# Attention in steps of 256 queries by two key tiles, two steps per array switch, with the FFN residual formed from x times rstd

**Profile.** How to read it: one execution, slowest core, us unless ns; L and a number is a source line. 1 busy time by engine, 2 the same in 40 slices (tenths; PEclk the granted TensorE clock), 3 DMA queues, 4 the chain that set the end, 5 groups by cost and what they waited for, 6 DMA issues and landing times.

```text
span 632.0 us, 18806 instructions; the slowest of 8 cores (626.6 to 632.0 us)
## 1 busy us (share of the span) xinstructions
PE 586.3 (93%) x6656; PEld 333.2 (53%) x6656; DVE 367.3 (58%) x798; ACT 530.3 (84%) x602; POOL 29.9 (5%) x50
## 2 busy tenths in 40 slices
PE   1879999999999999999999999989998999899984
PEld 0346555666555556665547655545555545555541
DVE  0435455655688888223574275756468544778666
ACT  0325799999999999999977779999999999899964
POOL 5000100000010000000100000011001000010100
PEclk9989999999999999999999999999999999999998
DMA  7999901101331111002300000034002330234507
GB/s 121 174 231 318 248 12 36 24 29 36 68 85 36 34 36 18 2 3 35 51 2 2 2 2 3 2 69 101 36 35 69 54 82 34 60 85 96 133 37 200
DMA packets 12617, 42.67 MB, mean 68 GB/s; under 512 B 1776, under 2 KB 1904, under 8 KB 11632
## 3 DMA queue, kind: packets, MB, share of 16 engines
q0 software_dynamic: 6480, 27.27, 21.7%
q1 hardware_dynamic: 6048, 14.20, 6.6%
HBM read 43.56 MB, written 8.39 MB: 82 GB/s over the span
## 4 chain that ended last, share of the span: by engine, by line
PE 75%; DVE 6%; ACT 6%; DMA 6%; issue 5%; POOL 1%; DVEq 0%; ACTq 0%; POOLq 0%; SPq 0%
PE ps_sc L540 20%; PE ps_j L494 18%; PE ps_pv L569 17%; PE ps_j L504 9%; PE ps_j L523 7%; ACT PT L621 5%; DMA wq<-wqg 3%; DMA tab_s<-tab 2%; PE ps_sc L552 2%; DVE on_s L749 1%; PE ps_j L514 1%; DMA xr<-bfrep 1%; DVE bn L786 1%; DVE bn L787 1%; ACT yqT L602 1%
## 5 line engine op out<-in xcount | busy, mean ns | idle before, releaser
L621 ACT ACTIVATE PT<-ps_sc 128x1024 bf16<-128x1024 f32 x512 | 500.4, 1024 | 54.3 <-PE ps_sc L540 40.7
L569 PEld LDWEIGHTS ps_pv<-va,PT 128*128 128x128 bf16 x4096 | 186.9, 97 | 76.6 <-issue 10.6
L569 PE MATMUL ps_pv<-va,PT 128*128 128x65 bf16 x4096 | 203.6, 193 | 3.9 <-DVE on_s L749 3.3
L540 PE MATMUL ps_sc<-qT,kT 64*128 64x512 bf16 x896 | 174.5, 386 | 6.9 <-ACT PT L621 3.1
L494 PE MATMUL ps_j<-xT,wk 128*128 128x512 bf16 x256 | 78.5, 398 | 15.9 <-DMA xT<-xTc 14.9
L494 PE MATMUL ps_j<-xT,wq 128*128 128x512 bf16 x256 | 81.5, 392 | 0.3 <-DMA wq<-wqg 0.3
L504 PE MATMUL ps_j<-wv,xT 128*128 128x256 bf16 x512 | 74.8, 275 | 0.5 <-DMA wv<-wvg 0.5
L523 PE MATMUL ps_j<-wfq,yqT 128*128 128x512 bf16 x240 | 72.1, 383 | 2.3 <-DVE raw L679 1.2
L540 PEld LDWEIGHTS ps_sc<-qT,kT 64*128 64x128 bf16 x896 | 43.7, 92 | 38.9 <-issue 17.2
L691 DVE TENSOR_TENSOR va<-ps_j,bv_s 128x512 bf16<-128x512 f32 x32 | 22.1, 693 | 60.2 <-PE ps_j L504 42.4
L504 PEld LDWEIGHTS ps_j<-wv,xT 128*128 128x128 bf16 x512 | 41.3, 98 | 28.8 <-issue 25.2
(11 more groups left out here) (66 smaller groups left out, 315.8 us busy)
## 6 DMA issues: line engine op xcount, KB each, us to landing
xr<-x POOLq DMA_DIRECT2D x4, 2048.0 KB, 55.8
xr<-bfrep POOLq DMA_DIRECT2D x16, 512.0 KB, 5.7
out<-zf SPq DMA_DIRECT2D x15, 512.0 KB, 3.1
wst<-wfh SPq DMA_DIRECT2D x16, 256.0 KB, 2.8
xT<-xTc POOLq DMA_DIRECT2D x3, 1024.0 KB, 31.7
wk<-wkg POOLq DMA_DIRECT2D x8, 256.0 KB, 5.4
wq<-wqg POOLq DMA_DIRECT2D x8, 256.0 KB, 9.5
wv<-wvg POOLq DMA_DIRECT2D x4, 512.0 KB, 8.6
```

The costliest lines, as they stand in the source:

```text
L540: i = e.matmul(ps_sc[:, n % 2, half * 512:(half + 1) * 512], kT[r0:r0 + 64, g % 2, hp, kt * 128:(kt + 1) * 128], qT[r0:r0 + 64, q_block(2 ...
L569: i = e.matmul(ps_pv[:, half, t * 65:t * 65 + 65], PT[:, n % 4, half * 512 + t * 128:half * 512 + (t + 1) * 128], va[:, g % 2, kt, h * 65: ...
L621: e.activation(PT[:, n % 4, :], ps_sc[:, n % 2, :], AF.Exp, bias=SHIFT, scale=0.125).then_inc(exp_done, 1)
```

**Timings so far.**

| what | value |
|---|---|
| time, median of 3 (lowest, highest) | 633.49 us (632.84, 660.52) |
| profiled execution: span of its slowest core (its own time) | 632.0 us |
| PE busy | 586.3 us (93%) |
| PE weight loads | 333.2 us (53%) |
| ScalarE busy | 530.3 us (84%), of which 512 exponentials 500.4 |
| VectorE busy | 367.3 us (58%) |
| ScalarE idle before exponentials | 54.3 us, 40.7 of it released by score matmuls |
| granted TensorE clock of the slowest core | 0.994 |
| chain that ended last | PE 75%, DVE 6%, ACT 6%, DMA 6%, issue 5% |

**Reference program.**

```python
xq = (x @ wq_w.T + wq_b).reshape(bs, seq_len, H, HD)      # xk, xv alike
xq = _apply_rope(xq, cos, sin)                            # xk alike
scores = jnp.einsum('bhqd,bhkd->bhqk', q, k) / np.sqrt(HD)
attn = jax.nn.softmax(scores.astype(jnp.float32), axis=-1)
out = jnp.einsum('bhqk,bhkd->bhqd', attn, v)
...
x = _layernorm(x + attention(x), axis=-1)
x_mat = quantize_e4m3(x2d, SCALE).astype(jnp.float16)
w_mat = quantize_e4m3(weight, SCALE).astype(jnp.float16)
out2d = (x_mat @ w_mat.T).astype(jnp.float32) * (SCALE * SCALE) + bias
x = _layernorm(x + out2d, axis=-1)
```

**Change tried.**

- Steps: 256 queries by two key tiles, so 64 blocks of 8 steps, one head pair each. The exponential keeps its 128 x 1024 elements; a step has four score matmuls of 256 columns and eight of PV.
- Two steps form a period: the scores of both, then the PV of both, with job parts behind the PV or, in odd periods from 9 on, ahead of it.
- Score slots: three (two in the first 16 steps, where the third one's bank holds the PV sums of block 1). PV and jobs have one bank each. Transposes of FFN tiles go through a score slot.
- The first two blocks (same head pair, queries 0 to 511) alternate step by step.
- V is projected for one head pair at a time (128 columns), four key tiles per job, and x transposed is loaded in chunks of 256 rows ahead of the second pair's weights.
- The FFN sum reads `xr` times rstd instead of a normalized `xr`; the mean times rstd is a constant of the row, which the second layernorm takes out. The bias is added by DMA to the sum; for tiles 14 and 15 the bias is there first.
- Weight quantization is cut into three parts per chunk; ScalarE's log and root for the statistics stand on either side of an exponential.

```diff
+BLOCKS = [(p, c) for p in range(4) for c in range(8)]
+BLOCKS += [(p, c) for p in range(4, 8) for c in range(2)]
+BLOCKS += [(p, c) for c in range(2, 8) for p in range(4, 8)]
+NB = len(BLOCKS)
+NSTEP = 8 * NB
+NPER = NSTEP // 2
...
+MMS = {"K": 8, "Q": 8, "V": 32, "F": 8}
...
+def step(n):
+
+    return (n % 2, n // 2) if n < 16 else (n // 8, n % 8)
+
+
+def slot(n):
+
+    return n % 2 if n < 16 else (n + 2) % 3
...
+JOB_FIRST = set(range(9, NPER, 2))
...
-        ps_sc = ctx.enter_context(nc.psum_tensor("ps_sc", [128, 2, 1024], F32))
-        ps_pv = ctx.enter_context(nc.psum_tensor("ps_pv", [128, 2, 512], F32))
-        ps_j = ctx.enter_context(nc.psum_tensor("ps_j", [128, 2, 512], F32))
+        ps_sc = ctx.enter_context(nc.psum_tensor("ps_sc", [128, 3, 1024], F32))
+        ps_pv = ctx.enter_context(nc.psum_tensor("ps_pv", [128, 512], F32))
+        ps_j = ctx.enter_context(nc.psum_tensor("ps_j", [128, 512], F32))
...
+        def acc_of(b):
+
+            return ps_sc.ap()[:, 2, 0:260] if b == 1 else ps_pv.ap()[:, 0:260]
+
+        def t_slot(t):
+
+            return slot(2 * T_AT[t] + 2) if t < TAIL else slot(NSTEP + t - TAIL - 3)
...
+            def load_x(c):
+                e.dma_start(out=xT[:, c], in_=xt_h[c]).then_inc(ld_x[c], 16)
...
+            load_w(wk, wk_h, ld_wk, 0)
+            load_x(0)
+            load_w(wq, wq_h, ld_wq, 0)
+            load_x(1)
+            load_w(wv, wv_h, ld_wv, 0)
+            for c in range(2, 8):
+                load_x(c)
...
-            for i in range(NT - 1):
-                e.wait_ge(y_ok, i + 1)
-                if i:
-                    e.wait_ge(y_bias, 16 * i)
-                e.dma_start(out=xr[:, i, :], in_=bf_h, accum_op=ALU.add).then_inc(y_bias, 16)
...
+            def add_bias(t):
+                e.wait_ge(dve_out, DVE_EVACS[JIDX["F", t, 1]])
+                if t:
+                    e.wait_ge(z_bias, 16 * t)
+                e.dma_start(out=zf[:, t % 4, :], in_=bf_h, accum_op=ALU.add).then_inc(z_bias, 16)
...
                     for m in range(lo, hi):
-                        st, cc = 2 * v + m // 8, m % 8
-                        i = e.matmul(ps[:, (m // 8) * 256:(m // 8 + 1) * 256],
-                                     xT[:, st // 4, cc, (st % 4) * 128:(st % 4 + 1) * 128], wv[:, cc, :],
-                                     start=(m == 0), stop=(m == 15), skip_group_check=True)
-                elif kind == "T":
-                    _, t, half = job
-                    if lo == 0:
-                        e.wait_ge(yq_ok, t + 1)
-                        e.wait_ge(eye8_ok, 1)
-                    for m in range(lo, hi):
-                        ct = 4 * half + m
-                        i = e.matmul(ps[:, m * 128:(m + 1) * 128], yq8[:, t % 2, ct * 128:(ct + 1) * 128],
-                                     eye8[:], start=True, stop=True)
+                        k, cc = m // 8, m % 8
+                        i = e.matmul(ps[:, k * 128:(k + 1) * 128],
+                                     xT[:, 2 * v + k // 2, cc, (k % 2) * 128:(k % 2 + 1) * 128], wv[:, p % 2, cc, :],
+                                     start=(m == 0), stop=(m == total - 1), skip_group_check=True)
...
             def scores(n):
-                b, kt = n // NT, n % NT
-                g, qc, hp = block_of(b)
+                b, sub = step(n)
+                p, c = BLOCKS[b]
                 if n >= 2:
-                    e.wait_ge(exp_done, n - 1)
-                if b < SPLIT:
-                    if kt == 0:
-                        e.wait_ge(rope, 4 * (UNIT["Q", 2 * g + hp, qc] + 1))
-                    if kt % 4 == 0 and qc == 0:
-                        e.wait_ge(rope, 4 * (UNIT["K", 2 * g + hp, kt // 4] + 1))
+                    e.wait_ge(exp_done, n - 1 if n <= 17 else n - 2)
+                if n == 18:
+                    e.wait_ge(nrm, NRM_READ[1])
+                    evicted(e, JIDX["Q", 0, 1])
+                if n % 2 == 0:
+                    for t, m in T_AT.items():
+                        if m == n // 2 - 1:
+                            e.wait_ge(t_dve, t + 1)
+                            e.wait_ge(t_act, t + 1)
+                if sub == 0:
+                    e.wait_ge(rope, 4 * (UNIT["Q", p, c // 2] + 1))
+                if sub % 2 == 0 and b == FIRST_B[p]:
+                    e.wait_ge(rope, 4 * (UNIT["K", p, sub // 2] + 1))
+                for k in range(2):
+                    kt = 2 * sub + k
                     for half in range(2):
                         r0 = half * 64
-                        i = e.matmul(ps_sc[:, n % 2, half * 512:(half + 1) * 512],
-                                     kT[r0:r0 + 64, g % 2, hp, kt * 128:(kt + 1) * 128],
-                                     qT[r0:r0 + 64, q_block(2 * g + hp, qc) % 8, :],
-                                     start=True, stop=True, tile_position=(r0, 0))
-                else:
-                    q0 = 256 * hp
-                    if kt == 0:
-                        e.wait_ge(rope, 4 * (UNIT["Q", 2 * g, qc] + 1))
-                        e.wait_ge(rope, 4 * (UNIT["Q", 2 * g + 1, qc] + 1))
-                    for m in range(4):
-                        pr, half = m // 2, m % 2
-                        r0 = half * 64
-                        i = e.matmul(ps_sc[:, n % 2, half * 512 + pr * 256:half * 512 + pr * 256 + 256],
-                                     kT[r0:r0 + 64, g % 2, pr, kt * 128:(kt + 1) * 128],
-                                     qT[r0:r0 + 64, q_block(2 * g + pr, qc) % 8, q0:q0 + 256],
+                        i = e.matmul(ps_sc[:, slot(n), half * 512 + k * 256:half * 512 + k * 256 + 256],
+                                     kT[r0:r0 + 64, p % 4, kt * 128:(kt + 1) * 128],
+                                     qT[r0:r0 + 64, QPLACE[p, c // 2] % 8, (c % 2) * 256:(c % 2) * 256 + 256],
                                      start=True, stop=True, tile_position=(r0, 0))
                 i.then_inc(sc_done, 1)
 
             def pv(n):
-                b, kt = n // NT, n % NT
-                g, qc, hp = block_of(b)
+                b, sub = step(n)
+                p, c = BLOCKS[b]
                 e.wait_ge(exp_done, n + 1)
-                if kt == 0 and b:
-                    e.wait_ge(nrm, NRM_READ[b - 1])
-                if kt % 2 == 0 and b in (0, 8, 16, 18):
-                    evicted(e, JIDX["V", g, kt // 2])
-                for half in range(2):
-                    for t in range(4):
-                        h = 2 * (hp if b < SPLIT else t // 2) + half
-                        i = e.matmul(ps_pv[:, half, t * 65:t * 65 + 65],
-                                     PT[:, n % 4, half * 512 + t * 128:half * 512 + (t + 1) * 128],
-                                     va[:, g % 2, kt, h * 65:h * 65 + 65],
-                                     start=(kt == 0 and t == 0), stop=(kt == NT - 1 and t == 3),
-                                     skip_group_check=True)
+                if sub == 0 and b >= 2:
+                    e.wait_ge(nrm, NRM_READ[b - 1] if b > 2 else NRM_READ[0])
+                if sub % 2 == 0 and b == FIRST_B[p]:
+                    evicted(e, JIDX["V", p, sub // 2])
+                for k in range(2):
+                    kt = 2 * sub + k
+                    for half in range(2):
+                        for t in range(2):
+                            a = 65 * (2 * half + t)
+                            i = e.matmul(acc_of(b)[:, a:a + 65],
+                                         PT[:, n % 4, half * 512 + k * 256 + t * 128:half * 512 + k * 256 + (t + 1) * 128],
+                                         va[:, p % 4, kt, half * 65:half * 65 + 65],
+                                         start=(kt == 0 and a == 0), stop=(kt == NT - 1 and a == 195),
+                                         skip_group_check=True)
                 i.then_inc(pv_done, 1)
 
-            for n in range(-1, NEND):
-                if 0 <= n < NSTEP:
-                    scores(n)
-                for j, lo, hi in FILL.get(n, ()):
+            for m in range(-1, NPER + 1):
+                if 0 <= m < NPER:
+                    scores(2 * m)
+                    scores(2 * m + 1)
+                for t, at_m in T_AT.items():
+                    if at_m == m:
+                        transposes(t)
+                if m >= 1 and m not in JOB_FIRST:
+                    pv(2 * m - 2)
+                    pv(2 * m - 1)
+                for j, lo, hi in FILL.get(m, ()):
                     job_part(j, lo, hi)
-                for m in PV_AT.get(n, ()):
-                    pv(m)
+                if m in JOB_FIRST:
+                    pv(2 * m - 2)
+                    pv(2 * m - 1)
+
+            transposes(14)
+            transposes(15)
+            for j, lo, hi in FILL[NPER + 1]:
+                job_part(j, lo, hi)
...
+            def softmax(n):
+                e.wait_ge(sc_done, n + 1)
+                if n >= 4:
+                    e.wait_ge(pv_done, n - 3)
```

(232 more changed lines are left out.)

468 lines of the change are left out of this document (191 added, 277 removed), and 3 rows, old and new, of the table j.

**Estimate beforehand.** Taken as bounds: TensorE where projections or FFN matmuls interleave with attention, ScalarE's exponential a little behind. Terms: 28 + 8 - 3 + 3 + 3 = 39 us less, friction takes back 8, so 31 us less: 602 us, between 588 and 622.

**After the run.** Change in run time: -2.7%.

| | time, median (lowest, highest) | ratio to the kernel before, 95% interval |
|---|---|---|
| before, beside it | 633.16 us | 1 |
| after | 616.21 us (615.52, 649.49) | 0.9734 [0.9713, 0.9754] |

The change makes the kernel 17 us faster, 2.7%. The highest time of either kernel (649.49 and 660.52 us) is a disturbed execution: it counts in the median and in no ratio.

A forecast was written before the change was run, and what follows sets the result against it.

The forecast's parts named there:

- the friction: At block ends, twice as many and with one bank for PV: takes back some 8 us of the saving.
- Entry into full-array work: TensorE going from scores to full-array work, once in two steps: 256 x 0.11 = 28 us less.
- The way back from full-array work to scores: TensorE returning from full-array work to scores: perhaps 8 us less.
- Narrower matmuls: On TensorE, narrower matmuls and more weight loads: estimated to cost 3 us.
- ScalarE as the second bound at 1.02 us a step: In the loop, ScalarE's exponential a little behind TensorE; it decides how much of TensorE's saving shows.
- The 17 and 32 us by which two stretches were to shrink: Stretches 320 to 390 and 390 to 620 us at 1.02 us a step; 28 us counted, not 49.
- Third slot and startup, 3 us: A third score slot and fewer projections ahead of the first steps fill gaps: 3 us less.
- The tail, 3 us: Ahead of the last FFN sum, the 5.50 us bias transfer leaves the chain: about 3 us less.
- The case for a slower kernel: Jobs and block ends wait for VectorE: 82 us on top, about 676 us if nothing hid; slower had chance 0.08.

**Why the prediction was right in direction and range, with a gain too large by 14 us.**

**The main cause.** The kernel is 17 us faster (633.16 to 616.21 us) because TensorE changes between half-array scores and full-array work once in two steps and not in each. With one step per change again, the job parts next to their PV and all else kept, the kernel took 685.25 us, and about 50 of these 69 us are work of TensorE in the traces. The time of scores and PV for two steps went from 1.326 to 1.139 us, 48 us over 256 periods. The prediction of 602 us had the gain at 31 us. Its main miss is the friction: TensorE's waits and slow matmuls in the loop grew by 21 us, and it allowed 8.

**Entry into full-array work, 28 us.** The prediction read 0.11 us lost at each entry and counted 256 entries fewer. Right: eight score matmuls take 0.543 us where 0.43 would do without the entry, once per two steps.

**The way back from full-array work to scores, "perhaps 8 us".** Too small. PV or a job ahead of scores costs about 0.08 us more, in all about 20 us over 256 periods. Narrower matmuls were priced at 3 us; V shows 1.7.

**ScalarE as the second bound at 1.02 us a step.** Wrong, though no term hung on it. An exponential is recorded with 1.02 us, but two in a row start 0.92 us apart. TensorE sets the pace through most of the loop, and from 200 to 320 us the steps became slower (114 exponentials for 119) since projections now lie there. The 17 and 32 us by which two stretches were to shrink at 1.02 us a step are also mis-reckoned: 55 steps in 70 us and 198 in 230 us leave 14 and 28 us.

**Third slot and startup, 3 us.** The third score slot is no small extra but a condition: with two slots the kernel took 648.64 us, slower than before. Startup does bring step 16 to 61.5 us, from 71.0, but TensorE stands for 14.7 us in steps 0 to 55 where it stood for 7.7, and asking earlier for the rotary tables alone gave 609.8 us. That is 6.4 us of the missing gain.

**The tail, 3 us.** The prediction had the end come earlier because a 5.50 us transfer of the bias leaves the chain. Nothing came: 24.7 us follow the last exponential, against 24.1. The bias transfer left the chain, and VectorE took its place with a sum of 2.47 us for the last two tiles and the statistics of the two tiles before them. Keeping TensorE's clock up there with extra matmuls gave 615.01 us, 1.2 us less with intervals that overlap, so the clock isn't what held it.

```profile
594.80 1.45 PE ps_sc L514 x12
...
597.02 2.47 DVE zf L722 x2
...
599.49 0.60 DVE bn L796
```

These are rows of the chain of waits of the kernel after; they stand where the bias transfer stood before.

**Friction, 8 us.** This was the allowance for block ends, twice as many and with one bank for PV. It is the step that failed most: TensorE's standing in the loop grew by 21 us, from 31.8 to 52.9. About 7 us of it are the startup above. 7 us are in steps 56 to 319, where a single job bank and a single PV bank wait for VectorE; with VectorE's quantization moved by a period the wait at the job bank fell from 9.9 to 3.1 us, came back at the PV bank, and the time stayed (616.46 us). The other 7 us lie around the first FFN tiles and behind them:

```profile
392.00 0.43 DVE L755 TENSOR_TENSOR qT<-t,t 128x512 bf16<-128x512 bf16 x1 [0.17 <-PE ps_sc L539]
...
403.22 1.04 PE L539 MATMUL ps_sc<-qT,kT 64*128 64x256 bf16 x8 [0.84 <-DVE yqT L731]
...
404.19 1.00 PE L558 MATMUL ps_pv<-va,PT 128*128 128x65 bf16 x15
```

In these timeline rows of the kernel after VectorE is held by a rotary result whose place scores still read, with a block's normalization behind it, and later scores wait for the transposed tile in their slot to be evacuated. Behind these waits the granted clock stands at 0.5, from 402.0 to 408.8 us, and the scores of two steps take 0.97 us there (403.22 to 404.19), not 0.54. Of the 21 us I estimate 7 as such slow matmuls, 4 of them in the startup and 3 here; before, the clock was at 0.5 for 3.4 us of the loop, after for 20.5. The prediction had no term for it. The waits around the FFN tiles and the price of the clock in the loop were read from the trace and not tested by a run.

**The sum.** 48 us saved, about 8 of them replaced by other work in the loop, 21 turned into standing, 1.6 lost at start and tail: 17 us. The prediction had 36 us for entries and returns, less 3 for narrower matmuls, 3 for the third slot and startup, 3 for the tail, less 8 as friction: 31 us. Against that the returns gave 12 us more; friction took 13 more, other work in the loop 5 more, and third slot, startup and tail came out 8 us lower. So it is in part luck that the time fell into the stated range: two errors of 12 and 13 us stand against each other. The case for a slower kernel, 0.5 us at each of some 160 waits for VectorE, was the right mechanism at a size that did not come: the standing of all causes grew by 21 us.

**What to carry to other kernels.**

Count how often TensorE changes its tiling and price the change and the way back from the starts of the rows around it; here 0.2 us a pair made 48 us. A wider period needs the buffers for it: two steps in a row paid only with a third score slot, and the PSUM banks that it took from jobs and PV came back as waits for VectorE. When one engine's work shrinks, ask at once who is next at each of its waits: here tables that a faster startup waits longer for (VectorE 12.6 us, before 5.7), and a normalization that a single bank now exposes. And look at the granted clock of each stretch: the 0.5 stretches of this loop came where TensorE had stood before, and matmuls in them took nearly twice as long.

**What was not expected of the hardware.**

Exponentials in a row overlap. In the kernel after, the first two take 1.94 us together with 1.02 us each, so the second starts 0.92 us after the first:

```profile
26.13 1.94 ACT L629 ACTIVATE PT<-ps_sc 128x1024 bf16<-128x1024 f32 x2 [2.88 <-PE ps_sc L539]
```

The Trainium skill, "ScalarE: Activation LUTs", under What ACT_TABLE_LOAD costs, says that ACTIVATEs back to back overlap by about 93 ns; the 0.10 us here (1.02 less 0.92) agree.

The granted clock cost little in the tail, where VectorE holds the end. TensorE had no matmul from 590.1 to 594.8 us on the slowest core; the clock stood at 0.5, the level of 1.2 GHz, from 593.1 to 599.9 us, and 15 recorded matmuls took 4.76 us; with the extra matmuls 16 took 3.61 us at 2.4 GHz. The Trainium skill, "TensorE: Matmul & The Clock Gate", Part 1, tells of these two levels and that TensorE's recent activity picks between them, with which the rows agree; its advice to keep TensorE from idle stretches gained at most 1.2 us in this tail.
